# Routed feed-forward layer: b2 by one load, chunks 4 to 7 after the row stores, eight places for gathered rows, tiles written out

### What does this kernel compute?

```python
# x (2, 1024, 256), y = cond_8 (2, 8); G = E = 8, D = 256, H = 1024, float32
w_bot = einsum('bg,got->bot', y, weight * mask)
xf = (einsum('bnt,bot->bno', x, w_bot) + bias).reshape(2048, 256)
top1 = argmax(xf @ gate_w.T + gate_b, axis=-1)
for e in range(8):                     # only the rows with top1 == e count
    h = relu(xf @ w1[e].T + b1[e])
    y_e = h @ w2[e].T + b2[e]
    out += where(top1 == e, y_e, 0)
return x + out
```

### What was edited?

- b2 (8 x 256) was loaded as rows, broadcast over the partitions by 16 matmuls with the identity, and scaled by ScalarE. Now one DMA on SyncE's queue, behind chunks 0 to 3, writes it to all 128 partitions (1 MB), and the scale is applied where b2 is put into PSUM.
- Chunks 4 to 7 were issued between the row stores. Now chunks 4 and 5 are issued when all stores have landed, chunk 6 after the first gather, chunk 7 after the second, and the next ones after the third.
- The ring has eight places; the two new ones lie in a part of `stage` that is free by then.
- The 23 tiles were 2, a loop of 2 x 6, and 9 written out. Now all 23 are written out.
- TensorE: 10 dummy matmuls at the start for 8; a dummy between the matmuls that make the token list; six dummies that prime the PSUM banks for two; 24 dummies for 16, with no wait for the stores ahead of them; 4 more after the first transpose.
- VectorE makes the low part of tile 0 before it splits chunks 2 and 3.

```diff
-RING = 6
+RING = 8
+OWN_SLOTS = 6
...
-WARM = 8
+WARM = 10
...
-        rows_in = sb("rows_in", [P, RING, 2 * D])
+        rows_in = sb("rows_in", [P, OWN_SLOTS, 2 * D])
+        rows_in2 = stage[:, TT * D:TT * D + 2 * CW].rearrange("p (r n) -> p r n", n=2 * D)
...
         def slot_tiles(eng, tile, plans=True):
-            plan = tile(0, 0, 0, 1, plans and Plan(eng, 0))
-            tile(1, 1, 1, 1, plan)
-            with eng.Fori(0, LOOPS) as j:
-                plan = plans and Plan(eng, RING * j + 2)
-                for u in range(RING):
-                    plan = tile(RING * j + 2 + u, u % 2, (2 + u) % RING, j + 1 + (2 + u) // RING, plan)
-            plan = plans and Plan(eng, AFTER)
-            for i in range(AFTER, SLOT_TILES):
+            plan = plans and Plan(eng, 0)
+            for i in range(SLOT_TILES):
                 plan = tile(i, i % 2, i % RING, i // RING + 1, plan)
...
             for q in range(CPE):
                 load_chunk(0, q)
+            sp.dma_start(b2_all[:, :, :], b2.partition_broadcast(P)).then_inc(ld_b2, 16)
             for q in range(CPE):
                 confirm(q, 1)
             for n in range(len(STORES)):
                 store_rows(n)
-                if n < CPE - 1:
-                    load_chunk(1, n)
-            load_chunk(1, CPE - 1)
-            for q in range(CPE):
-                confirm(q, LOADED // CPE)
-
-            sp.wait_ge(x_in[0], 16)
-            sp.wait_ge(wbot0_ready, 1)
-            sp.wait_ge(wbot1_ready, 1)
+
+
             sp.wait_ge(rows_ps, TT)
             for n in range(len(STORES)):
                 sp.wait_ge(rows_stored[n], 16)
+            load_chunk(1, 0)
+            load_chunk(1, 1)
+            sp.wait_ge(x_in[0], 16)
+            load_chunk(1, 2)
+            sp.wait_ge(x_in[1], 16)
+            load_chunk(1, 3)
+            for q in range(CPE):
+                confirm(q, LOADED // CPE)
+
+            sp.wait_ge(x_in[2], 16)
+            sp.wait_ge(wbot0_ready, 1)
+            sp.wait_ge(wbot1_ready, 1)
             for q in range(IN_FLIGHT):
                 load_chunk(LOADED // CPE, q)
...
-            for n in range(E // 2):
-                act.wait_ge(b2_ps, n + 1)
-                a.mul(b2_all[:, 2 * n:2 * n + 2, :].rearrange("p a n -> p (a n)"), ps_b2[n], WSCALE * WSCALE).then_inc(b2_ready, 1)
             act.wait_ge(experts_known, 1)
...
-                a.copy(ps_y[b], b2_all[:, bass.ds(e, 1), :].rearrange("p a n -> p (a n)")).then_inc(y_seeded, 1)
+                if not late(i, 1):
+                    act.wait_ge(ld_b2, 16)
+                a.mul(ps_y[b], b2_all[:, bass.ds(e, 1), :].rearrange("p a n -> p (a n)"),
+                      WSCALE * WSCALE).then_inc(y_seeded, 1)
...
+            x_lo(0, 0)
             low(2)
             low(3)
-            x_lo(0, 0)
...
                 last = t_.matmul(ps_tok, oh_slot[:, t, :], tok_rhs[:, t, :], start=(t == 0), stop=(t == TT - 1))
-            last.then_inc(tok_ps, 1)
+                if t == TT - 1:
+                    last.then_inc(tok_ps, 1)
+                else:
+                    t_.matmul(psum[:, 3, 0:D], ones_h[:, :], ones_h[:, :].unsqueeze(1).to_broadcast([P, 2, P]),
+                              start=True, stop=True)
             pe.wait_ge(rows_ready, TT)
-            pe.wait_ge(ld_b2, 16)
-            for e in range(E):
-                last = t_.matmul(ps_b2[e // 2][:, e % 2 * D:(e % 2 + 1) * D], ident[0:E, e:e + 1].to_broadcast([E, P]), b2_rows[:, :],
-                                 start=(e % 2 == 0), stop=(e % 2 == 1), skip_group_check=True)
-                if e % 2 == 1:
-                    last.then_inc(b2_ps, 1)
-            for bank in (5, 6):
+            for bank in range(1, 7):
                 last = t_.matmul(psum[:, bank, :], ones_h[:, :], ones_h[:, :].unsqueeze(1).to_broadcast([P, 4, P]),
                                  start=True, stop=True)
             last.then_inc(primed, 1)
 
 
-            pe.wait_ge(routed, 1)
-            for n in range(len(STORES)):
-                pe.wait_ge(rows_stored[n], 16)
-            keep_clock_up(16)
+            keep_clock_up(24)
             pe.wait_ge(experts_known, 1)
...
             used = load_used(pe)
+            pe.wait_ge(routed, 1)
             turn_x(0, 0, 0, 1)
+            keep_clock_up(4)
```

More of the change, by code:

```diff
@@ L58 @@
 WSCALE = 64.0
-RING = 6
+RING = 8
+OWN_SLOTS = 6
 HALF = KH * P // 2
 SURE = TOK // P
-LOOPS = (SURE - 2) // RING
-AFTER = 2 + LOOPS * RING
 STORES = ((0, 6), (6, 10), (10, 13), (13, 15), (15, 16))
@@ L135, in build @@
         b2_all = sb("b2_all", [P, E, D])
-        b2_rows = sb("b2_rows", [E, D])
         y_all = sb("y_all", [P, B * G])
@@ L177, in build, with slot, xg, res @@
         tiles_used = sb("tiles_used", [P, 2], I32)
-        rows_in = sb("rows_in", [P, RING, 2 * D])
-        xg, res = rows_in[:, :, 0:D], rows_in[:, :, D:2 * D]
+        rows_in = sb("rows_in", [P, OWN_SLOTS, 2 * D])
+        rows_in2 = stage[:, TT * D:TT * D + 2 * CW].rearrange("p (r n) -> p r n", n=2 * D)
+        def slot(r):
+            return rows_in[:, r, :] if r < OWN_SLOTS else rows_in2[:, r - OWN_SLOTS, :]
+        def xg(r):
+            return slot(r)[:, 0:D]
+        def res(r):
+            return slot(r)[:, D:2 * D]
         xs = sb("xs", [P, 2, 2, D], F16)
@@ L191, in build @@
         ps_wbot1 = psum[:, 4, :]
-        ps_b2 = [psum[:, 1 + n, :] for n in range(E // 2)]
         ps_count, ps_tok = psum[:, 0, E * TT:2 * E * TT], psum[:, 0, 2 * E * TT:2 * E * TT + ST]
@@ L216, in build @@
         y_seeded = sem("y_seeded")
-        b2_ps = sem("b2_ps")
-        b2_ready = sem("b2_ready")
         h_seeded = sem("h_seeded")
@@ L401, in gather @@
                     pool.wait_ge(stored[i % RING], 16 * (i // RING))
-                g.indirect_dma_start(rows_in[:, i % RING, :], None, both_rows, token(i),
+                g.indirect_dma_start(slot(i % RING), None, both_rows, token(i),
                                      bounds_check=TOK - 1, oob_is_err=False).then_inc(x_in[i % RING], 16)
@@ L406, in scatter @@
                 pool.wait_ge(y_ready, i + 1)
-                g.indirect_dma_start(out, token(i), res[:, i % RING, :], None,
+                g.indirect_dma_start(out, token(i), res(i % RING), None,
                                      bounds_check=TOK - 1, oob_is_err=False).then_inc(stored[i % RING], 16)
@@ L433, in _ @@
             act.dma_start(gate_bias[:, :], gate_b).then_inc(ld_small, 16)
-            act.dma_start(b2_rows[:, :], b2).then_inc(ld_b2, 16)
             act.wait_ge(consts, 1)
@@ L526, in _ @@
             act.wait_ge(primed, 1)
-            act.wait_ge(b2_ready, E // 2)
             seed_h(0, 0, plan.next_expert)
@@ L718, in y_out @@
                 dve.wait_ge(y_ps, i + 1)
-                v.scalar_tensor_tensor(res[:, r, :], ps_y[b], 1.0 / (WSCALE * WSCALE), res[:, r, :],
+                v.scalar_tensor_tensor(res(r), ps_y[b], 1.0 / (WSCALE * WSCALE), res(r),
                                        ALU.mult, ALU.add).then_inc(y_ready, 1)
@@ L885, in turn_x @@
                 for k in range(KD):
-                    last = t_.transpose(ps_xT[b][:, k * P:(k + 1) * P], xg[:, r, k * P:(k + 1) * P], ident[:, :])
+                    last = t_.transpose(ps_xT[b][:, k * P:(k + 1) * P], xg(r)[:, k * P:(k + 1) * P], ident[:, :])
                 last.then_inc(xT_ps, 1)
```

### Where does the old version spend its time?

One profiled execution on the slowest core, in us unless ns is written; L12 is line 12 of the kernel. 1 busy time (PEld: TensorE's weight loads), 2 busy tenths in 40 slices (PEclk: granted clock), 3 DMA queues, 4 the chain that ended last, 5 costly groups with the idle time before them and its releaser, 6 DMA issues.

```text
span 182.5 us, 6237 instructions
## 1 busy us (share of the span) xinstructions
PE 161.6 (89%) x1790; PEld 135.7 (74%) x1791; DVE 121.3 (66%) x226; ACT 108.9 (60%) x197; POOL 60.5 (33%) x59
## 2 busy tenths in 40 slices
PE   5899899999789999599939899999999999999720
PEld 2247788754679999499838799999998998888620
DVE  0495999766498989679999637879774334542100
ACT  2507986132699899399986359988665543563000
POOL 8100000037400326262468646444435223222220
PEclk9999999657999999999999999999999999999985
DMA  4999999936998888888840330112212212010010
GB/s 93 353 408 412 397 372 306 405 125 169 382 364 265 268 314 244 286 228 314 303 165 12 80 99 18 37 57 86 54 58 70 70 55 60 29 34 31 4 34 0
DMA packets 13657, 32.22 MB, mean 177 GB/s; under 512 B 2611, under 2 KB 6843, under 8 KB 13632
## 3 DMA queue, kind: packets, MB, share of 16 engines
q1 hardware_dynamic: 8144, 23.34, 36.8%
q0 software_dynamic: 2688, 6.30, 10.9%
q10 hardware_dynamic: 2800, 2.27, 3.7%
HBM read 29.02 MB, written 6.95 MB: 197 GB/s over the span
## 4 chain that ended last, share of the span: by engine, by line
PE 45%; DMA 10%; issue 4%; POOL 3%; DVE 1%; DVEq 1%; ACT 0%; POOLq 0%; ACTq 0%
PE psum L914 22%; PE psum L898 21%; DMA rows_in<-both_rows,tok_of_slot 7%; DMA out<-rows_in,tok_of_slot 4%; POOL out L407 3%; PE psum L886 2%; DVE rows_in L719 1%; DVE hT L714 0%; ACT hT L521 0%; DVEq L606 0%; DVE xs L706 0%; DVEq L279 0%; DVEq L280 0%; DVEq L695 0%; DVEq L704 0%
## 5 line engine op out<-in xcount | busy, mean ns | idle before, releaser
L898 PE MATMUL psum<-xs,stage 128*128 128x128 f16 x1008 | 59.7, 219 | 2.0 <-issue 1.2
L914 PE MATMUL psum<-wsp,hT 128*128 x504 | 58.6, 273 | 1.8 <-issue 1.5
L898 PEld LDWEIGHTS psum<-xs,stage 128*128 128x128 f16 x1008 | 57.6, 98 | 3.2 <-issue 3.0
L914 PEld LDWEIGHTS psum<-wsp,hT 128*128 128x128 f16 x504 | 47.3, 98 | 9.0 <-issue 3.0
L407 POOL DMA_INDIRECT out<-rows_in,tok_of_slot x21 | 26.3, 1250 | 74.2 <-DVE rows_in L719 69.8
L402 POOL DMA_INDIRECT rows_in<-both_rows,tok_of_slot x21 | 29.7, 1413 | 41.4 <-issue 39.4
L606 DVE SCALAR_TENSOR_TENSOR wsp<-wsp x28 | 32.9, 1221 | 4.6 <-ACT wsp L487 4.2
L714 DVE SCALAR_TENSOR_TENSOR hT<-psum,hT 128x512 f16<-128x512 f32 x42 | 27.1, 684 | 12.8 <-ACT hT L521 11.3
L487 ACT ACTIVATE wsp<-wsp x28 | 27.8, 1051 | 3.3 <-issue 3.3
L499 ACT ACTIVATE xs<-psum,bias_col 128x128 f16<-128x128 f32 x42 | 13.2, 365 | 23.7 <-PE psum L886 23.1
L507 ACT ACTIVATE psum<-b_col 128x1024 f32 x21 | 21.4, 1018 | 9.5 <-issue 8.6
(11 more groups left out here) (104 smaller groups left out, 94.1 us busy)
## 6 DMA issues: line engine op xcount, KB each, us to landing
wsp<-w_all SPq DMA_DIRECT2D x32, 512.0 KB
wsp<-cond_w SPq DMA_DIRECT2D x4, 512.0 KB, 6.8
wsp<-x_t SPq DMA_DIRECT2D x2, 1024.0 KB, 10.9
both_rows<-x_rows ACTq DMA_DIRECT2D x2, 1024.0 KB, 11.9
both_rows<-stage SPq DMA_DIRECT2D x1, 768.0 KB, 5.3
both_rows<-stage SPq DMA_DIRECT2D x1, 512.0 KB, 5.8
both_rows<-stage SPq DMA_DIRECT2D x1, 384.0 KB, 5.9
rows_in<-both_rows,tok_of_slot POOLq DMA_INDIRECT x21, 3.7
```

What stands on the lines that cost most here:

```text
L898: last = t_.matmul(o, w1s[:, b, w:w + P], xs[:, b, xp, k * P:(k + 1) * P], start=False, stop=(c % 4 == 3 and k == KD - 1 and wp == 1), ski ...
L914: last = t_.matmul(ps_y[b], hT[:, b, hp, c * P:(c + 1) * P], w, start=False, stop=(c == KH - 1 and w is low), skip_group_check=True)
```

### How long did it take before?

| what | before |
| --- | --- |
| median time (3 runs) | 182.95 us |
| profiled execution: its time, its span | 184.31 us, 182.5 us |
| busy: TensorE, VectorE, ScalarE, GpSimd | 161.6, 121.3, 108.9, 60.5 us |
| mean granted TensorE clock | 0.956 |
| first transpose of a gathered tile (L886) | 45.6 us |
| first layer 1 (L898) starts | 47.4 us |
| a tile in the chain that ended last: transpose, layer 1, layer 2 | 0.22, 2.68, 2.62 us |
| end of the last layer 2 | 174.8 us |
| weight chunks moved | 32 of 512 KB |

### What was expected?

Bound by the chain of row stores, first gather and transpose up to the first tile, then by TensorE at about 5.5 us a tile except gather waits: 182.95 - 4.5 (opening) - 4.4 (ring) = 174.0 us, range 170.5 to 178.5.

### What happened to the run time?

Faster: a run takes 2.5% less time than it did.

The changed kernel took 177.88 us (median of ten runs, 177.18 to 178.63), the kernel before 183.06 us beside it (ten runs, 181.33 to 185.05). The ratio is 0.9745, with a 95% interval of 0.9703 to 0.9786: 2.5% faster. The ratio leaves out the runs of the kernel before that lay over 1.5% above its fastest, which is why it says 4.7 us where the medians differ by 5.2.

A forecast was written before the change was run, and what follows sets the result against it.

The forecast's parts named there:

- The opening: Up to the first tile: gather issued at about 36 us, first transpose from 45.6 to about 41, taking off 4.5 us.
- the step from the first transpose straight to the gain: Opening: the first transpose moving from 45.6 to about 41 us was taken as 4.5 us off the kernel's time.
- The b2 load: Opening: 1 MB loaded early, in place of 1.5 MB of chunks ahead of the last store, counted as nothing.
- the dummies would run at the full clock: Before the first transpose: 6 + 24 dummies from about 34 us, about 0.22 us each, ending at 40.5.
- its strongest rival: Clock falls at about 33 us, 30 dummies take 12.9, ring's 5.6 us given back: about 184 us; no chance of its own.
- The eight places: Ring of gathered rows: TensorE's 5.6 us of gather waits vanish, 1.2 us come back at VectorE, 4.4 us remain.
- The loop as nothing: The tiles: writing out the loop was counted as changing the time by nothing.
- the subtraction from the median: Last step of the sum: 4.5 and 4.4 us taken from 182.95 us, giving 174.0 us.
- the ring: The places for gathered rows: eight of them were to take off 4.4 us, 5.6 of gather waits less 1.2.

### Why was the prediction right in direction and in range, and 3.9 us too low?

The main cause of the gain is a pair: eight places for gathered rows, and weight chunks 4 to 7 issued behind the row stores. Eight places took away TensorE's waits for gathered rows: 5.6 us in the trace of the kernel before, none in the ring after. With six places put back into the changed kernel, with the loop or written out, none of eight runs was under 179.44 us (medians 185.04 and 186.15); with eight places none of the changed kernel's ten was over 178.63. The new order of loads put the first gather at 36.6 us for 39.1: with chunks 4 to 7 put back between the row stores the kernel took 181.02 us, 3.1 more than 177.88, and ten runs of each do not overlap. What one half gives alone is small and less sure: the medians of four were 185.04 us for the whole new opening alone and 181.83 for eight places with the old opening, beside 183.59 for the kernel before, all with runs 4 to 8 us apart. The lowest runs read 181.0 and 179.3, beside 180.0 for the kernel before and 177.2 for both halves. The b2 load, the b2 matmuls, the longer row of dummies and VectorE's new order were not each tried alone.

**The opening was to give 4.5 us; it gave 2.9.** The first gather was to be issued at about 36 us and to land at 40.5, as the dummies end, and the first transpose's lead was taken as the gain. The gather was issued at 36.6 and took 5.1 us, so that the first transpose came at 41.9 for 41. Chunks 4 and 5, issued 1 us ahead of it, ran beside it; with the chunks put back ahead of the stores it landed in 4.5. What the contention alone costs was not tried by itself. And the step from the first transpose straight to the gain left out VectorE: of the lead of 3.7 us at the first transpose 2.9 is left at tile 2. Half of the loss is at the second tile, which waits for VectorE: it must split two chunks and copy w1 before it makes the low part, the second float16 half, of that tile's rows (ready at 47.9 us). The other half comes one tile on, where layer 2 waits 0.22 us for VectorE again. With 34 dummies for 24 the hole and the low clock (0.50) were gone and the first layer 1 took 2.84 us for 4.20, yet the second still began at 47.84, against 48.02.

**The b2 load was counted as nothing.** The runs leave that open. With the b2 load and the chunks between the stores the first gather was issued at 40.95 us, without the load at 39.10 and 39.19; those are three traces, and the first is of an execution 3 us above its median.

**That the dummies would run at the full clock** was right: 24 took 5.34 us, 0.22 each, at 1.00. But the prediction misread the 16 of before: it gave them 0.43 us each and a clock of 0.50 throughout, and they took 5.18 us, 0.32 each, since the granted clock was back at 1.00 from 43.9 us on. The forecast does not rest on that, but the 12.9 us that its strongest rival gives the 30 dummies do.

**The eight places were to give 5.6 less 1.2 us; the traces give 4.1.** The mechanism was right, and so was its size in this pair of traces: the 5.6 us of gather waits are gone, and the other losses between tile 2 and tile 10 rose from 1.6 us to 3.1, by 1.5 for 1.2. They were said to come from VectorE at tiles with two chunks and a copy of w1. Those tiles ran at 5.52 us without a wait; all 3.1 us came where four chunks are split. There VectorE's four splits of 4.62 us stand ahead of the low part that layer 2 waits 1.23 us for, but another 0.65 is put down to ScalarE, and with 34 dummies the longest wait there, 1.5 us, was ScalarE's as well. So it is the two engines that split the chunks, and not VectorE alone.

**The loop as nothing** was right as far as the traces tell: over the last eleven tiles 63.5 us with the loop and 63.2 without, and 0.6 us more between span and execution time written out.

**The step that was most off in size is the last, the subtraction from the median.** The terms came from a trace of an execution of 184.31 us, 1.3 us above the median of the kernel before; the traced one after, 177.14, is 0.7 below its median. The two traces differ by 7.2 us in time, the medians by 5.2. The kernel before ran from 180.0 to 188.7 us in all, so its gather waits are not one number: with six places and the new opening they were 4.4 us in the fastest run (179.44 us) and 7.5 in a traced run of 186.47 us, and there two layers 1 of 4.35 and 4.47 us, for 2.84, followed at a lowered clock. Whether that is what lengthens every long run was not shown. The 3.9 us add up as 1.6 from the opening, 0.3 from the ring and 2.0 between traces and medians; this last is a difference taken, not a cause found. No error hid another: all three terms were too large.

### What carries over to other kernels?

A wait for a buffer that a DMA must first drain and another fill is worth what it is in a usual run, not in one trace; look at the spread of the times, and subtract from the traced execution's own time. Put small transfers that the next stage waits for ahead of the bulk loads of later stages, and count what is issued just before and just behind them too. When an engine's start moves forward, ask which engine feeds its second tile: the gain is the lead at the second or third tile, not at the first.

### What did the runs show of the hardware?

The gathers of 256 KB landed in 5.6 to 7.5 us (four of them) while chunks streamed at a DMA share of 0.85 to 0.87, and in 3.1 and 4.8 us at a share of 0.44. With six places and the loop one took 5.2 and another, late in the stream, 8.8. The Trainium skill, page "DMA: Bandwidth & Descriptors", section "Latency and other measured facts", says that the latency of an HBM access is 0.2 us on average and 2 us at high load. That is a growth of 1.8 us, against 3 us between the middles here (6.9 and 4.0): it could be a part of it, and the runs don't separate latency from shared bandwidth.

A scatter's issue on GpSimd took 4.60 us, for about 1.2, in six of seven traces, among them the kernel before (93.03) and the changed one (88.21), each time 0.9 us after VectorE began four splits in a row of 4.62 us. In the seventh, the fastest run with six places, the same pair at the same distance showed 1.19 us. One tile earlier five of the traces have a scatter 0.9 us into four such splits too (80.49 in the changed kernel), and it took 1.20 us in each. The Trainium skill, page "SBUF — State Buffer", section "Who interferes with whom", says that a VectorE instruction with two SBUF inputs contends with a GpSimd instruction that reads SBUF. The six long ones would fit that, the seventh and the five earlier ones do not, and what decides between them stays open. The spans of GpSimd in a profile are rough.

A hole of 2.3 us before 1.0 us of dummies was followed by a granted clock of 0.50 in the changed kernel, and with the same hole (2.23 us) the traced run with six places kept 1.00 there and a layer 1 of 2.84 us. Waits of 2.69 and 3.13 us in the ring were followed by a layer 1 of 4.35 and 4.47 us in one trace, waits of 2.10 and 3.02 us by 2.84 in another. So one trace does not tell whether a hole of that size lowers the clock.
